# A two-layer graph kernel: 56 turns with twenty gathered tiles, not 49 with twenty-four

**Trace summary.** How to read it: one execution, slowest core, us unless ns; L and a number is a source line. 1 busy time by engine, 2 the same in 40 slices (tenths; PEclk the granted TensorE clock), 3 DMA queues, 4 the chain that set the end, 5 groups by cost and what they waited for, 6 DMA issues and landing times.

```text
span 3337.1 us, 101261 instructions
## 1 busy us (share of the span) xinstructions
PE 2862.9 (86%) x36267; PEld 2471.8 (74%) x36268; DVE 1928.2 (58%) x5104; ACT 846.8 (25%) x2075; POOL 2445.9 (73%) x2412
## 2 busy tenths in 40 slices
PE   3199899899898898898969889998988989989998
PEld 3177777777777777787758777787877878778787
DVE  8855455455555555554576555565655556555565
ACT  2022222222222222222222222222222222222221
POOL 5077777777777777777747777777777777777775
PEclk9998889788888888888869998998999989999998
DMA  5022222222222222222212222222222222222222
GB/s 121 18 56 57 52 57 57 52 57 58 51 58 54 55 57 51 58 57 52 58 59 57 50 57 50 57 56 51 56 51 56 55 51 56 52 57 50 56 56 52
DMA packets 95766, 185.40 MB, mean 56 GB/s; under 512 B 42344, under 2 KB 42350, under 8 KB 95592
## 3 DMA queue, kind: packets, MB, share of 16 engines
q0 software_dynamic: 75264, 119.37, 17.8%
q1 hardware_dynamic: 20483, 65.80, 6.2%
HBM read 177.93 MB, written 7.07 MB: 55 GB/s over the span
## 4 chain that ended last, share of the span: by engine, by line
PE 60%; POOL 15%; issue 7%; DMA 7%; ACT 5%; DVE 5%; ACTq 0%; SPq 0%; DVEq 0%; POOLq 0%
PE ps L903 27%; PE ps L919 16%; POOL gath L566 15%; PE ps L883 10%; DMA gath<-table,idx 7%; PE ps L871 5%; ACT agg L722 4%; PE ps L924 1%; DVE swork L1129 1%; DVE swork L1130 1%; PE ps L893 1%; ACT idx L654 1%; ACT swork L750 0%; PE ps L933 0%; DMA onehot<-in_src 0%
## 5 line engine op out<-in xcount | busy, mean ns | idle before, releaser
L566 POOL DMA_INDIRECT gath<-table,idx x2352 | 2412.5, 1026 | 843.9 <-issue 699.6
L1265 DVE TENSOR_TENSOR swork<-swork,iotaT 128x768 bf16<-128x768 bf16 (+2 forms) x1580 | 752.6, 524 | 632.9 <-PE ps L903 622.1
L903 PE MATMUL ps<-h,swork 128*128 128x192 bf16 x8722 | 963.7, 267 | 0.0
L903 PEld LDWEIGHTS ps<-h,swork 128*128 128x128 bf16 x8722 | 790.9, 106 | 95.5 <-issue 70.6
L871 PE MATMUL ps<-onehot,gath 128*64 128x128 bf16 (+1 forms) x10584 | 540.5, 235 | 324.2 <-DMA gath<-table,idx 290.9
L871 PEld LDWEIGHTS ps<-onehot,gath 128*64 128x64 bf16 (+1 forms) x10584 | 481.7, 121 | 379.0 <-issue 363.7
L722 ACT ACTIVATE agg<-ps 65x384 f32<-65x384 f32 (+1 forms) x784 | 377.1, 490 | 927.9 <-PE ps L871 896.6
L883 PE MATMUL ps<-W,agg 65*96 65x65 f32 (+1 forms) x6272 | 600.5, 256 | 3.5
L883 PEld LDWEIGHTS ps<-W,agg 65*96 65x96 f32 (+1 forms) x6272 | 583.6, 173 | 12.7 <-issue 8.9
L919 PE MATMUL ps<-skeyhot,swork 128*64 128x288 bf16 x7056 | 587.0, 292 | 0.0
L732 ACT ACTIVATE swork<-ps 128x192 bf16<-128x192 f32 x784 | 259.8, 331 | 1274.0 <-PE ps L903 1273.9
(11 more groups left out here) (178 smaller groups left out, 870.5 us busy)
## 6 DMA issues: line engine op xcount, KB each, us to landing
swork<-sorted_src SPq DMA_DIRECT2D x100, 512.0 KB
gath<-table,idx POOLq DMA_INDIRECT x2352, 2.5
table<-h SPq DMA_DIRECT2D x10, 495.0 KB, 3.4
out_x<-h SPq DMA_DIRECT2D x5, 280.0 KB
xs<-in_x SPq DMA_DIRECT2D x1, 960.0 KB
onehot<-in_src SPq DMA_DIRECT2D x2, 288.0 KB
agg<-in_dst SPq DMA_DIRECT2D x2, 288.0 KB
onehot<-in_edge_type SPq DMA_DIRECT2D x2, 288.0 KB
```

The lines of the kernel that those rows point to most:

```text
L566: nc.gpsimd.indirect_dma_start(out=gath[:, b, c, 0:3 * DP], out_offset=None, in_=table[l], in_offset=bass.IndirectOffsetOnAxis(ap=idx[:, b ...
L903: last = nc.tensor.matmul(ps_pick[j % 2], sends[:, j % DEEP, t - c0, :], h3[:, t, :, 0:D], start=(t == c0), stop=(t == c1 - 1))
L1265: piece = nc.vector.tensor_tensor(sends[:, j % DEEP, t0 - c0:t1 - c0, :].rearrange("p t (k e) -> p t k e", e=8), offset[:, j * P:(j + 1) * ...
```

**Old kernel.**

| what | before |
|---|---|
| time, median of 3 runs | 3321.93 us (3321.59 to 3329.96) |
| profiled execution, its own time | 3339.23 us |
| its span | 3337.1 us |
| TensorE matmuls busy | 2862.9 us (86%) |
| GpSimd busy | 2445.9 us (73%) |
| VectorE busy | 1928.2 us (58%) |
| ScalarE busy | 846.8 us (25%) |
| gathers (L566) | 2352, 1026 ns each |

**Computes.**

```python
h = jnp.maximum(_layernorm(x, axis=-1), 0.0)
x = x + _L0_gnn_ref(h, L0_gnn_weight, src, dst, edge_type_16)      # 16 relations
h = jnp.maximum(_layernorm(x, axis=-1), 0.0)
x = x + _L1_gnn_ref(h, src, dst, edge_type_32, ...)                # 32 relations
# in layer 1:
seg_ids = receivers * N_REL + relation_types
agg = segment_sum(node_features[senders], seg_ids, num_nodes * N_REL)
aggregated = einsum('nri,rio->no', agg.reshape(num_nodes, N_REL, 64), rel_weights)
out = aggregated / in_degree[:, None] + node_features @ self_weight + bias
```

**Change tried.** A block has 3584 edges, two groups of ten gathered tiles and the same sorted part of 1024, so that a layer takes 56 turns. The units in which a group's sums are taken out of PSUM have four, three and three tiles, each with a PSUM bank of its own (0, 1, 6) for both groups; before, eight units of three tiles went round these three banks. TensorE's waits for gathers and for free banks follow the units. The one-hot matrices of a group are built in two halves of five tiles. A small result of the set-up moves to another bank.

```diff
-    BLK = 4096
+    BLK = 3584
-    GT = 12
+    GT = 10
-    BANKT = 3
-    UNITS = GT // BANKT
-    BANKS = [0, 1, 6, 0, 1, 6, 0, 1]
+    UNIT = [(0, 4), (4, 7), (7, 10)]
+    UNITS = len(UNIT)
+    BANKS = [0, 1, 6]
+    unit_of = [u for u, (c0, c1) in enumerate(UNIT) for c in range(c0, c1)]
...
-                            .then_inc(s_gath[l][b][c // BANKT], 16)
+                            .then_inc(s_gath[l][b][unit_of[c]], 16)
...
-                act.sem_inc(s_agg[l], 2)
+                act.sem_inc(s_agg[l], UNITS)
...
-                    for u in range(UNITS):
+                    for u, (c0, c1) in enumerate(UNIT):
...
-                        nc.scalar.activation(agg[0:MP[l], :, u * BANKT:(u + 1) * BANKT, :]
+                        nc.scalar.activation(agg[0:MP[l], :, c0:c1, :]
...
-                        u, i = divmod(c, BANKT)
-                        n = b * UNITS + u
+                        u = unit_of[c]
+                        c0, c1 = UNIT[u]
+                        i = c - c0
                         if i == 0:
-                            pe.wait_ge(s_gath[l][b][u], q * (16 * BANKT) + 16 * BANKT)
-                            pe.wait_ge(s_agg[l], q * (2 * UNITS) + (1, 2, 1, 3, 4, 5, 6, 7)[n])
+                            pe.wait_ge(s_gath[l][b][u], q * (16 * (c1 - c0)) + 16 * (c1 - c0))
+                            pe.wait_ge(s_agg[l], q * (2 * UNITS) + (b * UNITS + u + 1))
...
-                    pe.wait_ge(s_agg[l], q * (2 * UNITS) + ((b + 1) * UNITS + 2))
+                    pe.wait_ge(s_agg[l], q * (2 * UNITS) + ((b + 2) * UNITS))
...
-                        dve.wait_ge(s_tiles[l], q * (2 * UNITS) + (b * UNITS + (k + 1) * HOTU))
+                        dve.wait_ge(s_tiles[l], q * (2 * UNITS) + (b * UNITS + unit_of[(k + 1) * HOTT - 1] + 1))
```

More of the change, by code:

```diff
@@ L42, in two_layer_gnn_kernel @@
     assert HALVES == [1, 2]
-    BANKT = 3
-    UNITS = GT // BANKT
-    BANKS = [0, 1, 6, 0, 1, 6, 0, 1]
-    assert len(BANKS) == 2 * UNITS
+    UNIT = [(0, 4), (4, 7), (7, 10)]
+    UNITS = len(UNIT)
+    BANKS = [0, 1, 6]
+    assert UNIT[-1][1] == GT and len(BANKS) == UNITS
+    unit_of = [u for u, (c0, c1) in enumerate(UNIT) for c in range(c0, c1)]
     HOTS = 2
     HOTT = GT // HOTS
-    HOTU = UNITS // HOTS
     SN = 36
@@ L212, in two_layer_gnn_kernel @@
         ps_slot = ps[0:GN, 3, G:2 * G]
-        ps_rows = ps[0:1, 3, 2 * G:5 * G]
+        ps_rows = ps[0:1, 7, 0:3 * G]
         ps_skey = ps_flat[:, 4 * 512:4 * 512 + ST * P].rearrange("p (j r) -> p r j", r=P)
@@ L721, in take_tiles @@
                         act.wait_ge(s_tiles[l], q * (2 * UNITS) + (b * UNITS + u + 1))
-                        nc.scalar.activation(agg[0:MP[l], :, u * BANKT:(u + 1) * BANKT, :]
+                        nc.scalar.activation(agg[0:MP[l], :, c0:c1, :]
                                              .rearrange("p r c n -> p c r n"),
-                                             ps[0:MP[l], BANKS[b * UNITS + u], 0:BANKT * COLS]
-                                             .rearrange("p (c r n) -> p c r n", c=BANKT, r=RC),
+                                             ps[0:MP[l], BANKS[u], 0:(c1 - c0) * COLS]
+                                             .rearrange("p (c r n) -> p c r n", c=c1 - c0, r=RC),
                                              ACT.Copy).then_inc(s_agg[l], 1)
@@ L870, in tiles @@
                             for half in range(HALVES[l]):
-                                last = nc.tensor.matmul(ps[half * D:half * D + M[l], BANKS[n], i * COLS:(i + 1) * COLS],
+                                last = nc.tensor.matmul(ps[half * D:half * D + M[l], BANKS[u], i * COLS:(i + 1) * COLS],
                                                         gath[:, b, c, part * DP:part * DP + M[l]],
@@ L874, in tiles @@
                                                         start=(part == 0), stop=(part == 2))
-                        if i == BANKT - 1:
+                        if c == c1 - 1:
                             last.then_inc(s_tiles[l], 1)
                 def relations(q, b):
-                    pe.wait_ge(s_agg[l], q * (2 * UNITS) + ((b + 1) * UNITS + 2))
+                    pe.wait_ge(s_agg[l], q * (2 * UNITS) + ((b + 2) * UNITS))
                     pe.wait_ge(s_acc[l], pe_spans.value() + 1)
```

**Estimate beforehand.** GpSimd's one-by-one issue of gathers was taken as the bound: 56 turns of both layers at 54.2 us are 3035, plus 201 outside the turns, less some 5, about 3232 us, range 3190 to 3300.

**Effect.** The edit saved 3.5% of the run time.

The changed kernel takes 3207.34 us, the median of four runs (3205.62 to 3211.08), against 3322.66 us before in the same comparison: a ratio of 0.965 (95% interval 0.9633 to 0.9667), 115 us less. The profiled execution of the change took 3207.13 us, with a span of 3205.4 us.

A forecast was written before the change was run, and what follows sets the result against it.

The forecast's parts named there:

- What bounds the kernel: GpSimd, issuing gathers one by one: 461.1 us busy plus 133.5 us issue gap in 600 us of the first layer.
- Four gathers take their own price off a turn: GpSimd's turn: 20 gathers at the old price cost 26.2 and 26.8 us; 56 turns are 149 us less.
- TensorE's fixed work is paid a seventh more often but fits: TensorE's pick, scatter and relation matmuls: paid 14% more often, needing some 25.5 and 26.8 us a turn without most waits.
- the term that it named without a size: TensorE's relation matmuls: a stationary side narrowing from 96 to 80 columns may give a little more; no size given.
- The way to a slower kernel: TensorE's clock keeps its dips, TensorE binds at 27.3 and 28.1 us a turn: 3337 us; chance of slower 0.08.
- The term for collisions: Each turn: 0.5 to 0.7 us above GpSimd's floor for collisions and what is left of the slow clock.
- The 201 us outside the turns: Set-up and the passage between layers: 201 of the 3322 us before, carried over to the changed kernel.
- the 5 us for shorter set-up: Outside the turns: some 5 us less for shorter first gathers and set-up.

**Why the prediction was right, and where it missed.**

The main cause is the number of gathers per turn. Before, GpSimd issued 24 indirect DMAs a turn back to back, 1.31 us each in the first layer and 1.34 in the second, which makes 31.5 and 32.2 us, and that was the turn. The change leaves 20 per turn and pays for them with seven more turns per layer. With the kernel before left as it was, 49 turns and all its matmuls, but 20 gathers a turn instead of 24 (four tiles kept the rows of the first turn), the time was 2885.47 us and the turns 26.28 and 27.81 us; with four gathers that nothing reads added to each turn of the changed kernel, it was 3759.91 us, and the gathers' period 31.2 and 32.1 us. Neither run changed a matmul. Of the gathers it is GpSimd's issuing that sets the pace: GpSimd starts each one 0.30 us after the end of the one before, though its rows land only 2.5 us after the issue, and the DMA engines are busy for a quarter of the time (0.24 and 0.25 in the windows). That is read from the profiles.

**What bounds the kernel: right.** The prediction took GpSimd as the limit, from its 600 us of busy time and issue gaps in 600 us, although the page of the profile calls it 73% busy and TensorE 86%. The Trainium skill, in Perfetto Trace Analysis, section Identifying the Most-Contended Engine, says to find the engine that is the bottleneck by occupancy, GpSimd among them, and that matmul busy time is no good measure of how near TensorE is to its roofline. The trace qualifies the first: GpSimd's occupancy was 73% while it set the pace, since the 0.30 us between two gathers is not counted as busy. Nor did matmul busy time show TensorE's room: with four gathers a turn left out and every matmul kept, it fell in the second layer from 28.9 to 27.45 us a turn.

**Four gathers take their own price off a turn: right.** The prediction expected GpSimd's floor at 26.2 and 26.8 us. The turns went from 31.45 to 26.21 us and from 32.30 to 27.05, 5.24 and 5.25 us less. Four gathers are 5.24 us at 1.31 and 5.36 at 1.34; the second layer fell 0.1 us short of that because the gathers that are left cost 1.35 each. Seven more turns cost 7 times 53.3, 373 us, and the 48 old turns' saving is 48 times 10.5, 504 us; the difference is the 131 us that the loops are shorter.

**TensorE's fixed work is paid a seventh more often but fits: right in direction, and mis-sized.** The prediction said that the granted clock falls to 0.50 behind each wait for gathers and would stay up without the wait, so that TensorE needs 25.5 and 26.8 us and not the 27.3 and 28.1 that its busy time promised. The granted clock rose from 0.86 to 0.93 in the first layer and from about 0.95 to 1.00 in the second, 1.2 GHz for a small part of the time and 2.4 for the rest, and TensorE's busy time per turn became 24.8 us (567.0 of 600 us, in turns of 26.21) and 25.9 us, 0.7 and 0.9 less than it said. Most of that is the term that it named without a size, the relation matmuls whose stationary side narrows from 96 to 80 columns: in the second layer, at a granted clock of 1.00, they took 249 ns each in the kernel before with 20 gathers and 236 in the changed kernel, and 64 a turn make 0.8 us. Without it the 26.8 us were right: 27.45 us less a sixth of the tile matmuls, 0.7, is 26.7.

The waits for gathers show where the granted clock falls. Before, it was 0.50 in the two microseconds behind a wait of 2.72 us, and 1.00 fourteen microseconds later, with TensorE at work. The Trainium skill, in TensorE: Matmul & The Clock Gate, section HAM oscillation, describes such a loop in which waits for DMA bring the clock down again and again; by that rule, the trace agrees. The clock follows the gathers and is not the cause: with the four useless gathers it went back to 0.85 in the first layer, and the turn of 31.24 us there is again 24 gathers, at 1.30 us each.

**The way to a slower kernel did not come.** It needed the granted clock to keep its dips, so that TensorE would set the turn; the kernel would then have taken 3337 us. Most of the dips went with the waits, as said above.

**The term for collisions was mis-sized.** The prediction added 0.5 and 0.7 us a turn to the floor, for collisions and what is left of the slow clock, 26.7 and 27.5 us. The first layer stands on the floor (26.21), the second 0.25 us above it. That is 56 times 0.94, 53 us too much.

**The 201 us outside the turns were mis-sized too, and by luck hid more than half of it.** They came from the timed median of before less 49 turns of the profiled execution, which was 16 us longer than the median. The first turn's gathers are issued ahead of the loop, so that each layer has one turn of gathers less in the loop than turns. The count takes that turn out of the time all the same, 63.8 us for both layers before and 53.3 after, and so leaves about 10 us more outside. And the 5 us for shorter set-up did not show: the time outside the gathers' loops is 273.4 us before and 272.7 after. These are some 31 us in the other direction. Minus 53 and plus 31 are 22 of the 25 us between 3232 and the measured 3207.

**In the second layer another limit lies on the gathers', which the prediction did not name.** With two more gathers taken out of each turn of the changed kernel it took 3149.57 us; the first layer's turn fell from 26.21 to 25.09 us, the second's stayed at 27.03, while GpSimd waited 3.4 us in each turn. So in that layer the changed kernel gains nothing more by fewer gathers. By the chain that ends last the other limit is the loop from TensorE's last sums through VectorE's turn end to TensorE's first sums of the next turn, in which TensorE waits 0.75 us. That part was read, and not tried by a run.

**The new units and banks by themselves bring no gain.** With them alone, in groups of twelve tiles and 49 turns, the kernel took 1.004 times as long as before (1.0027 to 1.0053).

**What to carry to other kernels.**

An engine that issues many small DMAs can set the pace at a busy share of 73%: add its issue gaps to its busy time before calling it free, and ask for the price of one issue. When work can be moved from such an engine to another, compare both per turn, and take the other engine's need at the clock that it will have once its waits are gone. To tell which engine sets the pace, take a little work away from one alone: if the turn follows, it was that one, and if it stops, the next limit has been found.

**What the runs showed of the hardware.**

A gather is not always 0.94 us long. In the second layer of the kernel after, the gathers at the same places of every turn are longer. GpSimd's timeline there, then VectorE's of the same time (start, us, what):

```profile
2399.85 1.25 POOL L566 DMA_INDIRECT gath<-table,idx  x1 [0.30 <-issue]
2401.41 1.20 POOL L566 DMA_INDIRECT gath<-table,idx  x1 [0.30 <-issue]
2402.91 1.48 POOL L566 DMA_INDIRECT gath<-table,idx  x1 [0.30 <-issue]
2404.70 0.95 POOL L566 DMA_INDIRECT gath<-table,idx  x1 [0.30 <-issue]
...
2409.69 0.94 POOL L566 DMA_INDIRECT gath<-table,idx  x1 [0.30 <-issue]
...
2416.41 0.94 POOL L566 DMA_INDIRECT gath<-table,idx  x1 [0.30 <-issue]
```

```profile
2399.75 1.88 DVE L1266 TENSOR_TENSOR swork<-swork,iotaT 128x768 bf16<-128x768 bf16 x4
2401.55 0.93 DVE L1279 TENSOR_SCALAR skeyhot<-siotaK,skeys 128x1152 bf16<-128x1152 int16 x2
...
2402.76 1.56 DVE L1237 TENSOR_TENSOR onehot<-iotaK,keyw 128x1280 bf16<-128x1280 bf16 x2
...
2407.82 0.18 DVE L1343 TENSOR_TENSOR accT<-accT,ps 64x36 f32 x1 [0.60 <-issue]
```

While VectorE runs its long bf16 operations one after another, gathers take 1.20 to 1.48 us; while it has no long operation, 0.94 or 0.95. Not every long operation lengthens one: the gather at 2416.41 took 0.94 us beside two of them (2416.47 to 2417.50). Over the whole second layer of the kernel after, the 275 gathers with no VectorE operation of 0.35 us or more beside them took 0.94 us in the mean, and the 384 with 0.9 us or more of such operations beside them 1.18. The Trainium skill, in SBUF — State Buffer, section SBUF: two separate sides, says that GpSimd can't write the descriptors of its DMAs while VectorE holds the port that they share. The longer gathers fit that, but no run here took VectorE's operations away, so the cause is not shown. The mean gather of the second layer took 1037 ns before, 1047 after, and 1087 in the kernel before with 20 gathers, with VectorE busy 348, 386 and 399 of 600 us. But VectorE's busy share does not tell the cost by itself: in the first layer it rose from 323 to 376 of 600 us with the change, and the mean gather went from 1007 to 1004 ns.

The second layer's turns after the change are also nearly of one length: from the third on, their gathers start 27.0 or 27.1 us apart, but for one of 27.5, with neither GpSimd nor TensorE seen waiting for the other by more than a gap of 0.3 us. The kernel before with 20 gathers does the same at another length: there they start 27.8 us apart, GpSimd shows no pause either, and its gathers are longer instead. So a GpSimd that shows no pause is not by that alone the limit; taking gathers away told it. Why the two stay in step with so little play was not tried.
